# Third parts of a recurrent state written as bf16 instead of fp32 words

**Profile.** The page is one execution under the profiler, slowest core; times in us unless marked ns, Lnnn a source line. Parts: engine busy times, 40 slices in busy tenths (PEclk is TensorE's granted clock), DMA queues, the critical chain, the costliest instruction groups (busy, mean ns, idle before and its releaser), DMA issues.

```text
span 2210.4 us, 156044 instructions
## 1 busy us (share of the span) xinstructions
PE 2080.2 (94%) x63415; PEld 1981.4 (90%) x63415; DVE 1969.1 (89%) x17710; ACT 1205.2 (55%) x8449; POOL 331.3 (15%) x784
## 2 busy tenths in 40 slices
PE   9999999999999999999999999999999999999998
PEld 8898888988888888888988889888889888898888
DVE  8888888888888888888888888888888888888888
ACT  4555555555555555555555555555555555555555
POOL 3111111111111111111111111111111111111110
PEclk9999999999999999999999999999999999999999
DMA  2000000000000000000000000000000000000000
GB/s 63 17 23 14 24 23 14 23 14 23 24 14 24 20 18 24 14 24 23 14 24 14 23 24 14 23 19 19 24 14 24 23 14 23 14 23 23 14 19 14
DMA packets 20882, 45.65 MB, mean 21 GB/s; under 512 B 2752, under 2 KB 2880, under 8 KB 20160
## 3 DMA queue, kind: packets, MB, share of 16 engines
q1 hardware_dynamic: 19728, 35.66, 5.0%
q10 hardware_dynamic: 432, 0.02, 0.0%
HBM read 18.89 MB, written 16.78 MB: 16 GB/s over the span
## 4 chain that ended last, share of the span: by engine, by line
PE 54%; DVE 35%; ACT 6%; issue 4%; POOL 0%; DMA 0%; ACTq 0%; POOLq 0%
PE bank L309 45%; DVE bank L527 14%; DVE bank L517 11%; ACT bank L421 6%; PE bank L296 6%; DVE arg_s L527 5%; DVE hist L483 3%; DVE hist L489 3%; PE bank L304 2%; PE bank L321 1%; POOL leak L218 0%; DMA bias_s<-bias_dram 0%; POOL hist L229 0%; POOL xpart L237 0%; POOL zu L233 0%
## 5 line engine op out<-in xcount | busy, mean ns | idle before, releaser
L309 PE MATMUL bank<-hist,wh_whole 128*128 128x24 bf16 x16384 | 1352.0, 174 | 124.8 <-DVE hist L489 124.7
L309 PEld LDWEIGHTS bank<-hist,wh_whole 128*128 128x128 bf16 x16384 | 1249.6, 97 | 223.2 <-DVE hist L489 199.3
L309 PE MATMUL bank<-hist,wh_rest 128*128 128x24 bf16 x16384 | 1337.1, 173 | 0.0
L309 PE MATMUL bank<-hist,wh_third 128*128 128x24 bf16 x16384 | 1336.8, 173 | 0.0
L309 PEld LDWEIGHTS bank<-hist,wh_rest 128*128 128x128 bf16 x16384 | 1260.9, 97 | 0.0
L309 PEld LDWEIGHTS bank<-hist,wh_third 128*128 128x128 bf16 x16384 | 1227.4, 96 | 0.0
L421 ACT ACTIVATE bank<-bank 128x8 f32<-128x8 f32 x4096 | 652.0, 162 | 956.2 <-DVE bank L517 941.7
L517 DVE TENSOR_REDUCE bank<-bank 128x8 f32<-128x24 f32 x4096 | 726.9, 192 | 234.2 <-PE bank L309 234.2
L489 DVE TENSOR_TENSOR hist<-hist 128x8 f32<-128x8 f32 x4092 | 615.2, 161 | 0.0
L483 DVE TENSOR_TENSOR hist<-hist 128x8 f32<-128x8 f32 x4092 | 584.3, 163 | 0.0
L527 DVE TENSOR_TENSOR_SCAN bank<-bank,zu 128x16 f32<-128x16 f32 x3072 | 495.1, 191 | 0.1
(11 more groups left out here) (32 smaller groups left out, 823.9 us busy)
## 6 DMA issues: line engine op xcount, KB each, us to landing
xpart<-x_dram SPq DMA_DIRECT2D x64, 256.0 KB, 3.0
y_dram<-ybuf SPq DMA_DIRECT2D x63, 256.0 KB, 2.0
wz_whole<-wz_dram SPq DMA_DIRECT2D x4, 256.0 KB, 4.6
wh_whole<-wh_dram SPq DMA_DIRECT2D x4, 256.0 KB, 6.6
y_dram<-ybuf SPq DMA_DIRECT2D x1, 240.0 KB, 2.0
alpha_s<-alpha_dram ACTq DMA_DIRECT2D x1, 2.0 KB, 3.3
hist<-h_dram ACTq DMA_DIRECT2D x1, 16.0 KB, 3.8
bias_s<-bias_dram ACTq DMA_DIRECT2D x1, 2.0 KB, 4.3
```

The costliest lines, as they stand in the source:

```text
L309: return pe.matmul(part_sets(slot, j), w_block("h", w, j, k), upper(hist[:, (slot - 1) % BODY, :, cols(k)]), start=False, stop=False, skip ...
```

**Timings so far.**

| what | value |
|---|---|
| median of three runs | 2211.29 us |
| profiled execution, its own time | 2212.26 us |
| its span | 2210.4 us |
| granted TensorE clock | 0.999 |
| TensorE matmul busy | 2080.2 us, 94% |
| VectorE busy | 1969.1 us, 89%, 17,710 instructions |
| ScalarE busy | 1205.2 us, 55% |
| GpSimd busy | 331.3 us, 15% |

**Computes.**

```python
Wh = W[:, :D]
Wz = W[:, D:]
leak = 1.0 - alpha

def step(h, z_t):
    gate = jax.nn.sigmoid(h @ Wh.T + z_t @ Wz.T + b)
    h_new = jnp.tanh(h * leak + gate * z_t)
    return (h_new, h_new)
_, hs = jax.lax.scan(step, h_t, jnp.swapaxes(z, 0, 1))
# out: x + swapaxes(hs, 0, 1)
```

**Patch.** The third part of the state is written through `upper(...)`: eight bf16 values per partition, each in the upper half of its 4-byte word, in place of eight fp32 words. The lower halves are no longer written by this instruction. The operands read are the same, and so are the order of the instructions and the semaphores. The third parts of the initial state, which GpSimd writes once, stay as they were.

```diff
                 dve.wait_ge(h_rest[j], count)
                 rest = hist[:, slot, 1, cols(j)]
-                dve.tensor_tensor(hist[:, slot, 2, cols(j)], rest, upper(rest), ALU.subtract).then_inc(h_split[j], 1)
+                dve.tensor_tensor(upper(hist[:, slot, 2, cols(j)]), rest, upper(rest), ALU.subtract).then_inc(h_split[j], 1)
```

**Outcome.** The edit hardly moved the run time (+0.24%).

The kernel with the change takes 2216.51 us (2216.37 to 2216.94), the kernel before 2211.31 us in the same measurement (2210.78 to 2211.62): ratio 1.0024, 95% interval 1.0015 to 1.0032, or 5.2 us more. Spread over 1,024 steps that is 5.1 ns per step.

A forecast was written before the change was run, and what follows sets the result against it. The prediction took a closed loop of 1,024 steps, 2.16 us each, through TensorE, VectorE and ScalarE as the bound. It added 2.2 us, about a third of 6.1 us, to 2211.3 us: 2213.5 us, range 2206 to 2222.

The forecast's parts named there:

- halving the written bytes saves nothing: Third-part write on VectorE: 8 elements stream at about 1 ns each, the rest of 161 ns is fixed, so no saving.
- the changed instruction lies in the loop and its longer time is paid once per step: Block 0's third part, 0.15 us, precedes TensorE's restart; a third part longer by d grows each of 1,024 steps by d.
- come just in time for the 24th matmul: Last third part: needed by the 24th matmul, due about 1003.62; d delays that matmul and the last third part alike.
- The size of d: Longer time of one third part: about 6 ns from set-up rows; a third of the resulting 6.1 us was taken, 2.2 us.
- the weight splits of the set-up: Set-up instructions comparing output types: median 692 ns with bf16 out, 685 to 687 with fp32, about 6 ns more for bf16.
- The undiscounted term: Path of 1,024 steps: 6 ns more each if fixed per instruction, 6.1 us in all.
- the discounted one: Same path: about a third of 6.1 us, 2.2 us, taken because four samples each are thin.
- a time within 0.2%: Whole kernel: time changes by no more than 0.2% either way; chance 0.54.
- slower by more than that: Whole kernel: slower by over 0.2%; chance 0.33.
- a finished write might come earlier, at 2205 us: Strongest opposing case: bf16 write finishes 6 ns earlier, releasing TensorE earlier each step, 2205 us; faster by over 0.2%, chance 0.13.

**Why the prediction had the path and the direction right and the size too small.**

The main cause, stated outright: VectorE takes about 4 ns longer for the third part of the state when it writes each bf16 into a 4-byte word of its own (165 ns in place of 161, in the mean of the four column blocks), and TensorE waits for two of the four third parts, block 0's and block 3's, in each of the 1,024 steps. In the traces the period of a step grew by 5.0 ns, which is 5.1 of the 5.2 us. With bf16 values written side by side the instruction took 161 ns and the kernel 2211.86 us against 2211.07 us; with them in the lower halves of the words 165 ns and 2215.78 us against 2211.22 us; with whole words in int32 161 ns and 2211.08 us.

**That halving the written bytes saves nothing: right.** The prediction read from 161 ns for 8 elements and 687 ns for 512 that nearly all of the instruction is fixed time. Eight bf16 side by side, half the bytes of eight fp32 words, took the same 161 ns. The Trainium skill, "VectorE: DVE Perf Modes", in the section on the TRN2 errata, gives (N + 151)/0.96 ns for an fp32 operation on two tensors. By it, as an estimate, 8 elements are 166 ns and 512 are 691; the traces have medians of 165 and of 685 to 687, and agree within 1%.

**That the changed instruction lies in the loop and its longer time is paid once per step: right.** The prediction had TensorE restart on block 0's third part, and the last third part, block 3's, come just in time for the 24th matmul, so that a third part longer by d would delay both alike. In every traced kernel the 24th weight load starts 52 to 56 ns after the last third part ends, in each of 940 steps, so this load waits too. With bf16 in block 0 alone the kernel took 2213.34 us against 2211.07 us, with it in block 3 alone 2213.45 us against 2211.22 us, and with it in blocks 1 to 3 2213.51 us against 2211.07 us: each of the two places costs a little under half of the loss by itself, and blocks 1 and 2 add no more than 0.2 us. With both late, the period grew by 5.0 ns for a first third part longer by 154.2 - 149.8 = 4.4 ns and a last one longer by 171.3 - 166.9 = 4.4 ns, against a kernel that writes int32 words and is timed equal to the one before. Paid once is the right count. The remaining 0.6 ns stays unexplained; with bf16 in the lower halves both were 4.5 ns longer, and the period grew by 4.3 ns.

The second wait weighs less than the first. A first load that was 3.0 ns later moved the 23rd matmul by 3.0 ns, and 0.8 ns of that were won back by the 26th. A 24th load that was 3.6 ns later stretched the matmuls from the 23rd to the 26th by 0.9 ns only, as they start some 20 ns behind their loads. The kernel with block 3 alone still lost 2.1 ns per step, since its first load came 0.7 ns later too, behind a third part of block 0 that is unchanged in its code; why, no run shows.

**The size of d, the longer time of one third part: this term was mis-sized.** The prediction had 6 ns from the weight splits of the set-up (692 ns with bf16 out, 685 to 687 with fp32 out), gave 6.1 us for it if it was fixed per instruction, and then took a third, 2.2 us, because it had four samples each. It measured 4.4 ns in the path and 5.2 us in all. The undiscounted term would have been off by 0.9 us, the discounted one by 3.0 us. So 2213.5 us was 3.0 us too low, though the range of 2206 to 2222 us held the result and slower was given more weight than faster. The largest chance, 0.54, stood on a time within 0.2%, and 0.33 on slower by more than that; the measured ratio of 1.0024 is just past the bound, with an interval from 1.0015 to 1.0032 that reaches to both sides of it.

**Where d comes from: read from the wrong rows, and close by chance.** The weight splits write their bf16 side by side; the change writes one per word. Eight bf16 side by side cost nothing in the third part (161 ns and 161 ns). The splits therefore are no measurement of what the change does: that their 6 ns lay near the measured 4.4 is luck. Whether those 6 ns grow with the 512 elements was not tried.

**That a finished write might come earlier, at 2205 us: not seen.** No form of the output that was run made the instruction shorter than the 161 ns of whole fp32 words.

The 4 ns do not follow the bytes that the output spans. Whole words and half words lie in the same 32 bytes, with eight elements each, and take 161 and 165 ns; eight bf16 in 16 bytes take 161 ns like whole words. The Trainium skill, "SBUF — State Buffer", in the section on the DMA port swizzle, has lines of 16 bytes with a penalty for each access that crosses into a new one, and says that bf16 can stride over up to 8 elements for free. By that rule a bf16 at every second place should cost nothing more; these runs show 4 ns per instruction, and for this instruction the measurement decides. What VectorE does in those 4 ns, no run here shows.

**What to carry to other kernels.**

In a recurrent kernel look for every wait that another engine's result ends in a step, and not only for the longest: here the summary of waits named one, and a second of some 4 ns carried part of the loss. Put the change back in parts and time each: here block 0 alone cost 2.3 us, block 3 alone 2.2 us and all four blocks 5.2 us. A wait of a weight load is not yet a wait of the matmuls behind it. Price a narrow write by rows that have its stride as well as its type, for type alone was free here and a half word per word was not. And when a few samples show a cost that would be fixed per instruction, keep its whole size as one case in the sum; a third of it is a time that neither case gives.

**What the runs showed of the hardware.**

- A VectorE subtraction of 8 fp32 values per partition takes 161 ns in the mean with its output as fp32 words, int32 words or bf16 side by side, and 165 ns with bf16 at a stride of 4 bytes, in the upper or the lower halves of the words.
- TensorE's weight load starts 53 to 55 ns after the end of the VectorE instruction that releases it, in the means of eight kernels and at both places of the step.
- TensorE makes up part of a late start behind a second wait: with the first load 3.0 ns later and the 24th where it was, the 23rd matmul started 3.0 ns later, the 26th 2.2 ns, and the period grew by 2.1 ns.
- A weight load a few ns late need not delay its matmul. In the kernel with int32 words the loads of a step mostly follow at 25 ns; where the gap ahead of the 24th was 30 ns or less, matmuls 23 to 26 took 75.4 to 75.7 ns in the mean for each gap, and at a gap of 32 ns 78.4 ns.
